# Exponentials over two and four heads at once in causal attention, and a third bank for their scores

**Profile.** One profiled execution on the slowest core, in us unless ns is written; L12 is line 12 of the kernel. 1 busy time (PEld: TensorE's weight loads), 2 busy tenths in 40 slices (PEclk: granted clock), 3 DMA queues, 4 the chain that ended last, 5 costly groups with the idle time before them and its releaser, 6 DMA issues.

```text
span 2411.6 us, 43371 instructions
## 1 busy us (share of the span) xinstructions
PE 2192.1 (91%) x15888; PEld 1646.5 (68%) x15888; DVE 1578.8 (65%) x4672; ACT 1204.8 (50%) x2902; POOL 499.3 (21%) x520
## 2 busy tenths in 40 slices
PE   4899999999998989898998988899998898899998
PEld 4777777777765666676666766677766766667666
DVE  5666667676774767666766765566666666566565
ACT  2366555556545655555555554344444444445341
POOL 3212232332221211211121221111211122111121
PEclk9999999999998989999999998998999999999899
DMA  3654635346554456554656653344344443444220
GB/s 108 189 131 99 165 106 153 96 126 161 152 149 125 110 170 175 141 156 121 175 164 129 182 117 63 68 81 85 78 87 92 92 93 71 77 81 86 43 31 14
DMA packets 184162, 273.96 MB, mean 114 GB/s; under 512 B 17745, under 2 KB 171585, under 8 KB 183758
## 3 DMA queue, kind: packets, MB, share of 16 engines
q1 hardware_dynamic: 183950, 271.18, 46.6%
HBM read 141.50 MB, written 130.26 MB: 113 GB/s over the span
## 4 chain that ended last, share of the span: by engine, by line
PE 66%; DMA 19%; DVE 7%; SPq 3%; issue 2%; ACT 2%; POOL 1%; DVEq 0%; POOLq 0%; ACTq 0%
PE ps L819 34%; PE ps L951 8%; PE ps L925 8%; PE ps L979 7%; PE ps L983 6%; DMA xres<-xkeep 5%; DMA out_dram<-xres 4%; DMA xkeep<-xres 2%; DMA qk_st<-ali 2%; PE ps L894 2%; DMA scr<-b_lo 2%; DVE const L1366 2%; SPq L782 2%; PE ps L940 1%; DMA qk_st<-scr 1%
## 5 line engine op out<-in xcount | busy, mean ns | idle before, releaser
L1157 ACT ACTIVATE stage<-ps 125x375 f32<-125x375 f32 (+2 forms) x1536 | 589.4, 430 | 505.3 <-PE ps L951 498.6
L925 PE MATMUL ps<-qk_st 96*125 96x376 f32 (+2 forms) x1536 | 439.3, 349 | 72.4 <-DMA qk_st<-ali 31.8
L1366 DVE TENSOR_REDUCE const<-ps 125x1 f32<-125x375 f32 x768 | 390.6, 540 | 146.0 <-PE ps L925 142.2
L951 PE MATMUL ps<-qk_st 100*125 100x376 f32 (+2 forms) x1536 | 435.2, 343 | 37.6 <-DVE const L1370 25.5
L1370 DVE CUSTOM_DVE_ANT_0 ps<-ps,const 125x250 f32<-125x250 f32 (+2 forms) x768 | 307.3, 436 | 148.4 <-PE ps L925 145.6
L925 PEld LDWEIGHTS ps<-qk_st 96*125 96x125 f32 x1536 | 274.6, 198 | 167.6 <-issue 53.0
L951 PEld LDWEIGHTS ps<-qk_st 100*125 100x125 f32 x1536 | 275.2, 193 | 158.3 <-issue 66.0
L819 PE MATMUL ps<-w_hi,a_lo 128*125 128x256 f32 (+1 forms) x960 | 333.8, 348 | 5.2 <-POOL a_lo L1446 2.3
L819 PE MATMUL ps<-w_hi,a_hi 128*125 128x256 f32 (+1 forms) x960 | 317.3, 331 | 0.0
L819 PE MATMUL ps<-w_lo,a_hi 128*125 128x256 f32 (+1 forms) x960 | 317.2, 330 | 0.0
L979 PE MATMUL ps<-stage,vs 125*32 125x375 f32 (+2 forms) x3072 | 292.6, 454 | 21.9 <-POOL stage L1474 17.0
(11 more groups left out here) (83 smaller groups left out, 3004.9 us busy)
## 6 DMA issues: line engine op xcount, KB each, us to landing
scr<-b_hi SPq DMA_DIRECT2D x384, 188.0 KB, 2.3
qk_st<-scr SPq DMA_DIRECT2D x192, 376.0 KB
scr<-b_lo SPq DMA_DIRECT2D x192, 188.0 KB, 2.5
qk_st<-scr SPq DMA_DIRECT2D x192, 188.0 KB
xkeep<-xres SPq DMA_DIRECT2D x32, 384.0 KB
xres<-xkeep SPq DMA_DIRECT2D x32, 384.0 KB, 3.8
hn<-xT_dram SPq DMA_DIRECT2D x16, 375.0 KB, 5.6
out_dram<-xres SPq DMA_DIRECT2D x16, 375.0 KB
```

The costliest lines, as they stand in the source:

```text
L925: pe.matmul(bank(*k)[0:TT, 0:cols], q_st[n][0:MROW, j, TT * i:TT * i + TT], k_st[n][0:MROW, j, 0:cols], start=True, stop=True).then_inc(se ...
L951: pe.matmul(bank(*k)[0:TT, 0:TP - q0], k_st[n][0:MROW + 4, j, TT * kt:TT * kt + TT], q_st[n][0:MROW + 4, j, q0:TP], start=True, stop=True) ...
L1157: act.activation(pt[SLOT["pt", (U, kt)]][0:TT, j, q0:T], bank("T", *at)[0:TT, q0 % 2:q0 % 2 + T - q0], ACT.Exp, scale=SCALE[p]).then_inc(s ...
L1366: dve.tensor_reduce(to, bank("S", *at)[0:TT, 0:T], AX.X, ALU.max, negate=True).then_inc(sems["s_max"], 1)
```

**Old kernel.**

| what | before |
|---|---|
| time, median of 3 runs | 2424.59 us (2421.78 to 2430.47) |
| the profiled execution: time, span | 2413.31 us, 2411.6 us |
| VectorE, GpSimd busy | 1578.8 us (65%), 499.3 us (21%) |
| TensorE weight loads (beside the products) | 1646.5 us (68%) |
| mean granted clock of TensorE | 0.946 of full speed |

**Task.**

```python
def _L0_attn_ref(x, w_in, w_out):              # x: 16 x 375 x 256
    qkv = jnp.einsum('ble,fe->blf', x, w_in)
    q, k, v = jnp.split(qkv, 3, axis=-1)
    ...
    scores = jnp.einsum('bhqd,bhkd->bhqk', q, k) * scale
    scores = scores + alibi_bias(H, L)[None]   # -inf where key > query
    attn = jax.nn.softmax(scores, axis=-1)
    ctx = jnp.einsum('bhqk,bhkd->bhqd', attn, v)
    ...
    return jnp.einsum('ble,fe->blf', ctx, w_out)
```

**Change tried.** In the causal stage, T products of two heads (second block of keys, 2 x 252 columns) or of four heads (third block, 4 x 126 columns) are written side by side into one bank, and one exponential reads them all. The first block keeps one bank and one exponential per head. The steps T and `ex` of the planner get the count `w` of heads, with their durations. T may hold three banks in place of two, in all passes. The triangle is still cleared once per block.

```diff
-BANKS = {"S": 2, "T": 2, "o": 1, "d": 1, "g": 3}
+BANKS = {"S": 2, "T": 3, "o": 1, "d": 1, "g": 3}
...
+def heads(p, kt):
+
+    return 2 ** kt if p == FIN else 1
...
             for kt in range(NT):
-                n = T - TT * kt if fin else T
-                for j in range(4):
+                n, w = T - TT * kt if fin else T, heads(p, kt)
+                e = []
+                for j in range(0, 4, w):
                     k = "T", U, kt, j
-                    p1 = add(k, "pe", pe_us(n) + .03, [("nr", U, j // 2)], p1,
+                    p1 = add(k, "pe", w * (pe_us(n) + .03), [("nr", U, (j + w - 1) // 2)], p1,
                              take=[("bank", k)] + ([("pt", (U, kt))] if j == 0 else []),
-                             drop=[("qk", U)] if (kt, j) == (NT - 1, 3) else [])
-                    add(("ex", U, kt, j), "act", act_us(n), [k], drop=[("bank", k)])
-                e = [("ex", U, kt, j) for j in range(4)]
+                             drop=[("qk", U)] if (kt, j + w) == (NT - 1, 4) else [])
+                    e.append(add(("ex", U, kt, j), "act", act_us(w * n), [k], drop=[("bank", k)]))
...
                     q0 = TT * kt // 2 * 2 if p == FIN else 0
-                    pe.matmul(bank(*k)[0:TT, 0:TP - q0], k_st[n][0:MROW + 4, j, TT * kt:TT * kt + TT],
-                              q_st[n][0:MROW + 4, j, q0:TP], start=True, stop=True).then_inc(sems["t_full"], 1)
+                    for x in range(w):
+                        mm = pe.matmul(bank(*k)[0:TT, (TP - q0) * x:(TP - q0) * (x + 1)],
+                                       k_st[n][0:MROW + 4, j + x, TT * kt:TT * kt + TT],
+                                       q_st[n][0:MROW + 4, j + x, q0:TP], start=True, stop=True)
+                    mm.then_inc(sems["t_full"], 1)
...
                     q0 = TT * kt if p == FIN else 0
-                    act.activation(pt[SLOT["pt", (U, kt)]][0:TT, j, q0:T], bank("T", *at)[0:TT, q0 % 2:q0 % 2 + T - q0],
+                    w, n = heads(p, kt), TP - q0 // 2 * 2
+                    src = bank("T", *at)[0:TT, 0:w * n].rearrange("p (x n) -> p x n", x=w)
+                    act.activation(pt[SLOT["pt", (U, kt)]][0:TT, j:j + w, q0:T], src[:, :, q0 % 2:q0 % 2 + T - q0],
                                    ACT.Exp, scale=SCALE[p]).then_inc(sems["exp"], 1)
```

**Outcome.** Change in run time: -3.3%.

The kernel after the change takes 2344.61 us (median of 4 runs, 2333.12 to 2348.51) against 2423.19 us before: a ratio of 0.967, 95% interval 0.963 to 0.971. The profiled execution took 2333.12 us, its span is 2331.4 us, 80.2 us less than before. Both profiled executions are some 10 us faster than their medians. The mean granted clock rose from 0.946 to 0.969.

A forecast was written before the change was run, and what follows sets the result against it. The prediction took TensorE to bound the kernel. From 2424.6 us it took 9 us for waits and 3 us for the new order, giving 2412 us, between 2386 and 2438.

The forecast's parts named there:

- ScalarE's saving lies beside the path: Causal stage: fewer exponentials save 54 us of ScalarE, which count only where TensorE waits or its gaps or clock change.
- little lies on the path: TensorE's waits for exponentials' banks (2.1 us) and the triangle (17.0 us): perhaps half goes, 9 us.
- Nine us: Gain forecast from TensorE's waits for the exponentials' banks and the triangle, perhaps half of which goes.
- the new order counts for 3 us: All three passes get a new order; gaps can shift either way by some 15 us, clock behind them; 3 us gain counted.
- the third bank matters little: TensorE runs ahead one more product, closing part of 100 us idle in the causal stage; projections lose a bank; no separate size.
- The way to a slower kernel: Banks held longer, other products wait, causal-stage clock falls from 0.93 to 0.92: about 2440 us; chance of slower 0.28.

The follow-up runs named there:

- an order changed for no reason: The kernel before with only the planner's price of an exponential raised by 1 ns, the same work in another order: 2409.3 us, ratio 0.995.

**Why the prediction was wrong.**

The main cause of the gain is that heads share a bank. The scores T (keys by queries) of a head and a block of keys take a PSUM bank for one turn: a product goes in, an exponential reads it, the bank is free again. Sharing puts two or four heads into one turn and cuts these takings from 12 to 7 per group of four heads. Sharing alone, with two T banks as before, took 2344.7 us against 2421.8 us, all of the 2344.6 us of the whole change; a third bank alone took 2408.2 us. And what sharing is worth grows when T has a single bank: from three banks it brings 64 us (2408.2 to 2344.6), from two 77 us (2421.8 to 2344.7), from one in the causal stage 269 us (2655.3 to 2386.7). The first two differ by 13 us, no more than an order changed for no reason did. With one bank and 7 takings the kernel even beats the kernel before with two banks and 12 (2386.7 against 2418.6 us).

By what way fewer takings pay with two banks is not shown. With one bank and 12 takings it is: the turns stand in a row, and for 1202 of the stage's 1244 us some group is between its first T product and its last exponential. With two it is 766 of 1010 us before, 596 of 997 us with a third bank alone and 620 of 942 us with sharing alone, so the third bank shortened the row at least as much and gained little. ScalarE's wait for T products doesn't follow the time of the kernel either. TensorE's idle time in the causal stage does: with all eight banks and two or three for T, 83 to 91 us in four orders with 12 takings, 29 to 57 us in four profiles with 7.

Point by point:

- That TensorE bounds the kernel and ScalarE's saving lies beside the path: this held as far as tested. ScalarE lost 50.2 us of busy time (54 were forecast), an exponential of 500 elements took 592 ns (590 forecast), and with all the exponentials single again, in the order of the changed kernel, the time was 2346.9 us, 2.3 us more.
- That little lies on the path, since TensorE waits 2.1 us for the exponentials' banks and 17.0 us for the triangle that GpSimd clears: this is the step that failed. Nine us were counted for it; sharing brought about 77. The forecast priced the turns of a bank by the waits that bear their name. But the order of this kernel is planned, and the plan puts other work into a wait that it foresees, so a turn shows hardly any wait of TensorE under its own name: in a piece of the timeline of before, a pair of products goes out every 1.6 us, with six products of the experts between. What sharing removed shows as gaps all over the stage and as a lower clock (next point).
- That the new order counts for 3 us and can shift the gaps by some 15 us, with the clock behind them: the forecast named the right mechanism and had its size far off. TensorE's idle time in the causal stage fell by 36 us, from 91 to 55, and its clock rose from 0.93 to 0.97, which gave 46 us more for the same products. An order changed for no reason moved the kernel by 12.5 us (2421.8 to 2409.3), so some 15 us was the scatter of orders, not the worth of fewer turns. No row stood behind the 3 us, though the planner simulates the order before anything runs: run from the kernels' source, it gives 2263 us before, 2232 us after and 2209 us for the fastest kernel here. It isn't a measurement either; for the third bank alone it gives 2287 us, a loss, where the chip was 14 us faster.
- That the third bank matters little: so it was. Alone it took 2408.2 us, 14 us less, no more than the order changed for no reason; with sharing it adds nothing. One bank fewer in all cost 47 us, so banks are scarce for the other work too, and a third T bank is taken from that work. That this is why it brings so little is argued, not shown.
- The way to a slower kernel (banks held longer, a clock of 0.92, 2440 us) didn't come: T holds banks for 555 us in all with sharing alone, 749 us before.

What is also not settled: how much of the 77 us is the luck of one order. With 12 takings and all eight banks, four orders with two or three T banks took 2408 to 2422 us; with 7 takings, three orders took 2345, 2345 and 2299 us. The classes stand 64 us apart, but the second scatters by 46 us. The kernel of 2299 us differs from sharing alone only in that each product is a step of its own for the planner. Keeping the experts' products from between the heads, with 12 takings, took 2411.5 us; other work filled the turns.

That a turn needs a whole bank is the kernel's design. The page "PSUM — Partial Sum Buffer" of the Trainium skill, section "PSUM bank collisions raise a hardware error", says that TensorE must not write a bank while another engine reads it in the same 32 partitions, even at other columns, and gives guarding by bank as the simple rule. The kernel does so; no run here tries it otherwise.

**What to carry to other kernels.**

Where a planner fixes the order, a small wait in the trace doesn't mean that the resource is cheap: count how often it changes hands. The wait of the engine on the other side is no measure either; here ScalarE's wait for T products was 204 us with the third bank alone and 197 us with shared banks alone, and the times were 2408.2 and 2344.7 us. Pack what is handed over (here two or four heads into one bank) before adding buffers: a third buffer brought no more than a change of order, the packing 77 us. To see what a buffer's turns cost, take one buffer away and compare the two designs; the difference grew here from 77 to 269 us. That shows what the turns cost when the buffer is scarce, and not yet what they cost at the size in use.

**What was not expected of the hardware.**

- The same product work cost 46 us less in the causal stage when 36 us of gaps went: the granted clock was 0.93 with 91 us idle of 1024, 0.97 with 55 of 942, and 0.86 with 245 of 1274 (one T bank, single exponentials). By way of the clock the gaps cost as much again here.
- The sum of idle time doesn't set the clock by itself. With shared banks and one T bank TensorE was idle 88 of 994 us, the share of the kernel before, at a clock of 0.97 in place of 0.93. Its idle time lies in shorter pieces: of over 2 us there are 5, in the kernel before 11, after the change 3. Of the 11 and 3, 10 and 3 are followed by a fall of the clock to half speed. That the length of the pieces is the reason isn't shown, and the kernel before has 21 falls in all.
- Single exponentials that stand back to back overlap in ScalarE's records: 512 of them in place of 192 long ones added 19 us of busy time, while the mean durations (389 x 256 + 303 x 256 - 592 x 192 ns) would make 63 us.
